# Attention and expert block: turning the outputs by 36 columns of the identity, GpSimd taking the normalising product and the gate preparations, and a ring of three PSUM banks from filling step -8

## The diff under test

The outputs are no longer transposed with all 128 columns of the identity: a product with 36 of them (9 of every 32) writes only the columns that are read, packed. The product of outputs and reciprocals moves from VectorE to GpSimd, into its step 2; the reciprocal stays. The gate preparations (the seven parts of `prepare`) move from VectorE's steps -12 to -6 to GpSimd's steps -16 to -10, with other instructions for the same values; their turns on TensorE move from steps -4 and -3 to -12 and -10, and the copy of the gate rows from VectorE to ScalarE. The ring of three banks begins at step -8 instead of -1.

```diff
         PIECES = {-22: ("proj", 4), -21: ("turn", 3), -20: ("proj", 5), -19: ("proj", 6), -16: ("proj", 7),
-                  -15: ("values", 2), -13: ("clear", 0), -4: ("gates", 0), -3: ("gate rows", 0)}
-        PREPARE = {-12: 0, -11: 1, -10: 2, -9: 3, -8: 4, -7: 5, -6: 6}
+                  -15: ("values", 2), -13: ("clear", 0), -12: ("gates", 0), -10: ("gate rows", 0)}
+        MISC_FREE = -9
+        PREPARE = {-16: 0, -15: 1, -14: 2, -13: 3, -12: 4, -11: 5, -10: 6}
...
-            return bank, past
-
-        RING_BANK, RING_PAST = ring_tables()
+            holder, prologue = {}, {}
+            for q in range(-LEAD_MA, 0):
+                exps = [(q, "exp", p) for p in range(QH) if q + LEAD_COL >= 0]
+                maxima = [(q, "max", pair) for pair, lead in ((0, LEAD_MA), (1, LEAD_MB)) if (q + lead) % KT == 0 and q + lead >= 0]
+                for item in exps[:2] + maxima + exps[2:]:
+                    at = bank[(q % STEPS, item[1], item[2])] if q >= RING_START else early_bank(item)
+                    prologue[item] = holder.get(at)
+                    holder[at] = item
+            return bank, past, prologue
+
+        def early_bank(item):
+            return 4 + item[2] % 2 if item[1] == "exp" else 7
+
+        RING_START = -8
+        RING_BANK, RING_PAST, RING_PROLOGUE = ring_tables()
 
         def ring_bank(q, kind, arg):
 
-            if q >= -1:
-                return RING_BANK[(q % STEPS, kind, arg)]
-            return 4 + arg % 2 if kind == "exp" else 7
+            return RING_BANK[(q % STEPS, kind, arg)] if q >= RING_START else early_bank((q, kind, arg))
...
-            past_q, past_kind, past_arg = RING_PAST[type(i) is int and i > 0][(q, kind, arg)]
-            eng.wait_ge(*ring_done(i, past_q, past_kind, past_arg))
+            past = RING_PROLOGUE[(q, kind, arg)] if q < 0 else RING_PAST[type(i) is int and i > 0][(q, kind, arg)]
+            if past:
+                eng.wait_ge(*ring_done(i, *past))
...
+            def prepare(n):
+
+                if n == 0:
+
+                    pool.wait_ge(s["mod_made"], 4)
+                    pool.tensor_scalar(sgn[:, :, :], mod[:, 2:6:3, :], 0.0, 2.0, ALU.is_ge, ALU.mult).then_inc(s["gates_made"], 1)
...
+                if n == 6:
+                    pool.wait_ge(s["gate_made"], 1 + E)
+                    pool.tensor_tensor(hit[:, :, :, :], hit[:, :, :, :],
+                                       ew[:, :, :].rearrange("p (o t) k -> p o t k", o=1).to_broadcast([P, E, CT, TOPK]),
+                                       ALU.mult).then_inc(s["gate_made"], 1)
+                    pool.wait_ge(s["gate_made"], 2 + E)
+                    pool.tensor_tensor(gate[:, :, :].rearrange("p t e -> p e t"), hit[:, :, :, 0], hit[:, :, :, 1], ALU.add).then_inc(s["gate_made"], 1)
+
+            def normalise(u_next, b, quad, half):
+
+                pool.wait_ge(s["o_rec_made"], u_next)
+                pool.tensor_tensor(heads[:, b, half, :, bass.ds(quad * QH * HD, QH * HD)].rearrange("p t (j d) -> p t j d", j=QH), o_raw[:, :, :, 0:HD],
+                                   o_rec[:, :, :].rearrange("p t (j o) -> p t j o", o=1).to_broadcast([P, CT, QH, HD]),
+                                   ALU.mult).then_inc(s["o_made"], 1)
...
+                if q in PREPARE:
+                    prepare(PREPARE[q])
+                if start_of(i, q - 2, 0):
+                    u, t, _ = stream(i, q - 2, 0)
+                    normalise(u + 1, i // 2, i % 2 * 2 + t // 2, t % 2)
...
-                src = ps[:, ring_bank(q, "out", h), 0:CH // 2].rearrange("p (t j w) -> p t j w", t=CT // 2, j=QH)
-                ac.activation(o_raw[:, h * CT // 2:(h + 1) * CT // 2, :, :], src[:, :, :, 0:VC], ACT.Copy).then_inc(s["o_copied"], 1)
+                src = ps[:, ring_bank(q, "out", h), 0:CT // 2 * QH * VC].rearrange("p (t j w) -> p t j w", t=CT // 2, j=QH)
+                ac.activation(o_raw[:, h * CT // 2:(h + 1) * CT // 2, :, :], src, ACT.Copy).then_inc(s["o_copied"], 1)
...
+                if piece == "gate rows":
+                    ac.wait_ge(s["gate_turned"], 1)
+                    ac.activation(gate_t[:, :], misc[0:E, :], ACT.Copy).then_inc(s["gate_t_sb"], 1)
...
+            def invert(u_next):
 
                 v.wait_ge(s["o_copied"], 2 * u_next)
+                if type(u_next) is not int or u_next > 1:
+                    v.wait_ge(s["o_made"], u_next - 1)
                 v.reciprocal(o_rec[:, :, :], o_raw[:, :, :, HD]).then_inc(s["o_rec_made"], 1)
...
-                if q < 0:
-                    if q == -1 and p == 1:
-                        pe.wait_ge(s["gate_t_sb"], 1)
-                    pe.wait_ge(s["exp_done"], XB * u + kt * QH + p + (2 if q == -1 and p == 0 else 1))
-                else:
-                    ring_free(pe, i, q, "exp", p)
+                if q == -LEAD_COL and p == 0:
+                    pe.wait_ge(s["exp_done"], 2)
+                ring_free(pe, i, q, "exp", p)
...
-                if q >= 0:
-                    ring_free(pe, i, q, "max", pair)
-                elif q == -1:
-                    pe.wait_ge(s["exp_done"], XB + 1 * QH + QH + 2)
-                elif v_next > 1 or pair > 0:
-                    pe.wait_ge(s["m_copied"], 2 * v_next - 2 + pair)
+                ring_free(pe, i, q, "max", pair)
+                if q == MISC_FREE:
+                    pe.wait_ge(s["gate_t_sb"], 1)
...
-                    mm = pe.transpose(ps[:, ring_bank(q, "out", h), t % 2 * P:(t % 2 + 1) * P], o_sb[:, t * P:(t + 1) * P], ident[:, :])
+                    dst = ps[:, ring_bank(q, "out", h), t % 2 * QH * VC:(t % 2 + 1) * QH * VC].rearrange("p (j w) -> p j w", j=QH)
+                    mm = pe.matmul(dst, o_sb[:, t * P:(t + 1) * P], ident[:, :].rearrange("p (j w) -> p j w", j=QH)[:, :, 0:VC],
+                                   start=True, stop=True)
...
```

More of the change, by code:

```diff
@@ L44, in adaln_block @@
     FT, TOPK = expert_indices.shape
-    assert FT == CH
+    assert FT == CH and TOPK == 2
     FB = FF // P
@@ L446, in low2 @@
                                    ALU.subtract).then_inc(s["part_low2"], 1)
+            def prepare(n):
+                if n == 0:
+                    pool.wait_ge(s["mod_made"], 4)
+                    pool.tensor_scalar(sgn[:, :, :], mod[:, 2:6:3, :], 0.0, 2.0, ALU.is_ge, ALU.mult).then_inc(s["gates_made"], 1)
+                    pool.wait_ge(s["gates_made"], 1)
+                    pool.tensor_scalar(sgn[:, :, :], sgn[:, :, :], -1.0, None, ALU.add).then_inc(s["gates_made"], 1)
+                if n == 1:
+                    pool.wait_ge(s["gates_made"], 2)
+                    pool.tensor_tensor(mag[:, :, :], sgn[:, :, :], mod[:, 2:6:3, :], ALU.mult).then_inc(s["gates_made"], 1)
+                    pool.wait_ge(s["gates_made"], 3)
+                    pool.tensor_scalar(mag[:, :, :], mag[:, :, :], 0.25, None, ALU.max).then_inc(s["gates_made"], 1)
+                    pool.wait_ge(s["gates_made"], 4)
+                    pool.tensor_tensor(mod[:, 2:6:3, :], sgn[:, :, :], mag[:, :, :], ALU.mult).then_inc(s["gates_made"], 1)
+                    pool.wait_ge(s["small_in"], 48)
+                    pool.wait_ge(s["gates_made"], 5)
+                    pool.tensor_scalar(gbb[:, :], mod[:, 5, :], bias_sb[:, 0:1], None, ALU.mult).then_inc(s["gbb_made"], 1)
+                if n == 2:
+                    pool.wait_ge(s["wo_in"], 16)
+                    for b in range(B):
+                        pool.tensor_scalar(wo_g[:, b, :], w_nat[:, 3, :], mod[:, 2, b:b + 1], None, ALU.mult).then_inc(s["wo_made"], 1)
+                if n == 3:
+                    pool.wait_ge(s["gbb_made"], 1)
+                    pool.wait_ge(s["ones_made"], 1)
+                    for b in range(B):
+                        pool.tensor_scalar(gbb_w[:, b, :], ones[:, :], gbb[:, b:b + 1], None, ALU.mult).then_inc(s["gbb_made"], 1)
+                    pool.tensor_copy(idx_f[:, :, :], idx_i[:, :, :]).then_inc(s["gate_made"], 1)
+                if n in (4, 5):
+                    pool.wait_ge(s["gate_made"], 1)
+                    for e in range((n - 4) * E // 2, (n - 3) * E // 2):
+                        pool.tensor_scalar(hit[:, e, :, :], idx_f[:, :, :], float(e), None, ALU.is_equal).then_inc(s["gate_made"], 1)
+                if n == 6:
[5 more added lines that the diff above has]
+                    pool.tensor_tensor(gate[:, :, :].rearrange("p t e -> p e t"), hit[:, :, :, 0], hit[:, :, :, 1], ALU.add).then_inc(s["gate_made"], 1)
@@ L705, in _ @@
             normalised(3)
[L706 to L741, removed]
@@ L748, in row_max @@
                                 AX.X, ALU.max, negate=True).then_inc(s["max_done"], 1)
-            def normalise(u_next, b, quad, half):
+            def invert(u_next):
                 v.wait_ge(s["o_copied"], 2 * u_next)
+                if type(u_next) is not int or u_next > 1:
+                    v.wait_ge(s["o_made"], u_next - 1)
```

(7 more changed lines are left out.)

## The computation

```python
mod = (_silu(L0_c) @ L0_wmod).reshape(L0_c.shape[0], 6, 1, -1)
sa, ca, ga, sb, cb, gb = (mod[:, 0], ..., mod[:, 5])
ga = (2 * (ga >= 0) - 1) * jnp.maximum(jnp.abs(ga), 0.25)   # gb alike
h = _layernorm(x, axis=-1) * (1 + ca) + sa                  # x: 2 x 1024 x 128, f32
# attention: 16 heads of 8 channels, softmax over 1024 keys
scores = jnp.einsum('bqhd,bkhd->bhqk', q, k) * scale
out = jnp.einsum('bhqk,bkhd->bqhd', softmax(scores), v)
x = x + ga * (out.reshape(B, S, D_MODEL) @ w_o.T)
h = _layernorm(x, axis=-1) * (1 + cb) + sb
# 8 experts of width 512, two per token, gelu, weighted sum, + bias
x = x + gb * ffn(h)
```

## Baseline

| | |
|---|---|
| median of 3 runs | 463.53 us |
| profiled execution | 465.91 us, span 464.0 us |
| PE busy | 425.4 us, 92% |
| DVE busy | 361.7 us, 78% (L747: 301.1 us, 256 of 1218 ns) |
| ACT busy | 332.6 us, 72% (L555: 271.0 us, 512 of 602 ns) |
| POOL busy | 30.3 us, 7% |
| chain that ended last, by engine | PE 59%, DVE 16%, issue 13%, ACT 7% |
| the chain's first lines | L969 19%, L747 14%, L917 14%, L937 9% |
| L956, PE, 128x128 | 64 of 299 ns |
| granted TensorE clock, 60 to 80 us / 80 to 100 us | 0.59 / 1.00 |

### One profiled run, no edit

One profiled execution on the slowest core, in us unless ns is written; L12 is line 12 of the kernel. 1 busy time (PEld: TensorE's weight loads), 2 busy tenths in 40 slices (PEclk: granted clock), 3 DMA queues, 4 the chain that ended last, 5 costly groups with the idle time before them and its releaser, 6 DMA issues.

```text
span 464.0 us, 8399 instructions
## 1 busy us (share of the span) xinstructions
PE 425.4 (92%) x2470; PEld 126.2 (27%) x2470; DVE 361.7 (78%) x465; ACT 332.6 (72%) x676; POOL 30.3 (7%) x95
## 2 busy tenths in 40 slices
PE   6597699999999999999999999999999999999996
PEld 6321211222222222222222222222222232344442
DVE  6878786889898998989898998989899814254333
ACT  1632266888897988888888988988888887633442
POOL 2014200310000000000000000000000000000000
PEclk8955757999999999999999999999999999999999
DMA  5483160002001000100010020002000420022220
GB/s 151 103 261 70 63 211 0 0 4 54 25 8 50 18 19 0 51 13 18 17 47 17 0 51 13 17 1 61 20 2 2 188 85 23 25 80 79 68 69 23
DMA packets 25578, 23.28 MB, mean 50 GB/s; under 512 B 3778, under 2 KB 22724, under 8 KB 25428
## 3 DMA queue, kind: packets, MB, share of 16 engines
q1 hardware_dynamic: 25120, 22.81, 16.7%
q10 hardware_dynamic: 436, 0.20, 0.2%
HBM read 14.30 MB, written 7.36 MB: 47 GB/s over the span
## 4 chain that ended last, share of the span: by engine, by line
PE 59%; DVE 16%; issue 13%; ACT 7%; DMA 2%; POOL 1%; DVEq 1%; ACTq 0%; SPq 0%; POOLq 0%
PE ps L969 19%; DVE negmax L747 14%; PE ps L917 14%; PE ps L937 9%; PE ps L1004 6%; PE ps L997 6%; ACT probs L555 6%; PE ps L877 2%; DMA w_nat<-in_L_attn_w_v_dram 1%; PE ps L989 1%; DMA k_buf<-k_rows 1%; DVE o_rec L753 1%; PE ps L882 1%; POOL resid L438 0%; ACT split L499 0%
## 5 line engine op out<-in xcount | busy, mean ns | idle before, releaser
L747 DVE TENSOR_REDUCE negmax<-ps 128x1 f32<-128x1024 f32 x256 | 301.1, 1218 | 33.4 <-PE ps L917 31.6
L555 ACT ACTIVATE probs<-ps 128x512 f32<-128x512 f32 x512 | 271.0, 602 | 55.4 <-PE ps L937 53.3
L937 PE MATMUL ps<-q_buf,k_buf 50*128 50x512 bf16 x512 | 170.0, 392 | 5.6 <-ACT probs L555 2.0
L917 PE MATMUL ps<-k_buf,q_buf 48*128 48x512 bf16 x512 | 156.1, 407 | 18.9 <-DVE negmax L747 15.4
L969 PE MATMUL ps<-probs,v_st 128*9 128x512 f32 x1024 | 136.2, 605 | 0.0
L917 PEld LDWEIGHTS ps<-k_buf,q_buf 48*128 48x128 bf16 x512 | 35.7, 95 | 160.5 <-DVE negmax L747 116.0
L937 PEld LDWEIGHTS ps<-q_buf,k_buf 50*128 50x128 bf16 x512 | 39.6, 93 | 61.2 <-ACT probs L555 52.3
L826 DVE TENSOR_TENSOR probs<-probs,gate_b 128x512 f32<-128x512 f32 x32 | 22.1, 692 | 30.2 <-ACT probs L597 30.2
L597 ACT ACTIVATE probs<-ps 128x512 f32<-128x512 f32 x32 | 18.9, 597 | 30.2 <-PE ps L997 30.2
L1004 PE MATMUL ps<-probs,w_sb 128*128 128x512 f32 x64 | 32.4, 593 | 0.6 <-DVE probs L826 0.6
L997 PE MATMUL ps<-h_t,w_sb 128*128 128x512 f32 x64 | 32.8, 594 | 0.0
(11 more groups left out here) (96 smaller groups left out, 160.5 us busy)
## 6 DMA issues: line engine op xcount, KB each, us to landing
w_sb<-in_L_ffn_w_dram SPq DMA_DIRECT2D x16, 256.0 KB, 2.8
q_buf<-q_rows SPq DMA_DIRECT2D x32, 96.0 KB, 2.1
k_buf<-k_rows SPq DMA_DIRECT2D x16, 192.0 KB, 3.2
gate_b<-gate_rows SPq DMA_DIRECT2D x1, 2048.0 KB, 7.2
q_rows<-split SPq DMA_DIRECT2D x3, 384.0 KB, 3.4
v_st<-v_all SPq DMA_DIRECT2D x8, 144.0 KB, 2.1
x_sb<-in_L_attn_x_dram SPq DMA_DIRECT2D x4, 256.0 KB, 4.9
q_buf<-mrow_sb SPq DMA_DIRECT2D x64, 2.0 KB
```

The lines of the kernel that those rows point to most:

```text
L555: ac.activation(probs[:, kt % PRING, COL_HEADS[p], :], ps[:, ring_bank(q, "exp", p), :], ACT.Exp, scale=SCALE).then_inc(s["exp_done"], 1)
L747: v.tensor_reduce(negmax[:, pair, par, t:t + 1], row_scores[m % 2].rearrange("p a k -> p (a k)"), AX.X, ALU.max, negate=True).then_inc(s[" ...
L917: mm = pe.matmul(row_scores[m % 2][:, a, :], q_buf[buf][rows, pair, t * P:(t + 1) * P], k_buf[buf // 2][rows, pair, a * 512:(a + 1) * 512] ...
L937: pe.matmul(ps[:, ring_bank(q, "exp", p), :], k_buf[buf // 2][rows, pair, kt * P:(kt + 1) * P], q_buf[buf][rows, pair, :], start=True, sto ...
```

## Measured

Slower: a run takes 1.1% more time than it did.

The changed kernel takes 469.38 us, the median of 4 runs (468.49 to 470.86); the kernel before took 463.67 us beside it. The ratio is 1.0111, with a 95% interval of 1.0083 to 1.0140: slower by 1.1%. The profiled execution took 469.33 us, its span is 467.5 us. From its page: the busy time of the engines, the chain by engine, and some of the costliest groups.

A forecast was written before the change was run, and what follows sets the result against it. Steady units were taken to set the time, bound by value product, column scores, exponential and freed ring bank. Units +4.6 us, filling -4, last unit's multiplication +0.2 made about +1 us: 464.5 us, range 457.5 to 470.

The forecast's parts named there:

- The blocked split: Steady units: GpSimd's split stands behind the multiplication, which waits for the reciprocal; about +0.33 us in 14 units, +4.6 us.
- the prediction's chain: Steady step: reciprocal ends at 227.49, turn starts near 228.7, next value product at about 230.25 instead of 229.78.
- what the freed VectorE gives back later in the unit: Later steps of a steady unit: freed VectorE returns some 0.1 us of the 0.47 lost.
- VectorE's gain: Steady units: moving the multiplication off VectorE saves it about 0.5 us a unit.
- strongest other outcome: Steady units: splits finish in time, units gain up to 0.45 us each, and the time is 454 us.
- The filling steps: Steps before the steady units: a third bank and earlier gate turns change the time by -4 us in sum.
- the number of steps that gain: Filling: six steps at full clock go from 2.87 to 2.38 us, giving 3.0; two at low clock about 0.6 each.
- the step with the gates' wait: End of the filling: the gates' wait before step -1 gives some 0.4 us.
- the price of moving the gate turns into steps at half clock: Filling: turned maxima and the gate turns moved into low-clock steps -12 and -10 cost about 0.6 us.
- The shorter turn: TensorE's turn of the outputs: the product with 36 columns frees TensorE time, off the path that sets the units' time.

## Afterwards

### Why the prediction was right on the direction of the units and wrong on the sizes

**The cause.** The change made the kernel slower, 469.38 us against 463.67, because GpSimd, which runs its program in order, now holds the multiplication of the outputs ahead of the split of the next maxima. The multiplication waits for VectorE's reciprocal, the split waits for the multiplication, and TensorE, which turns the split maxima, waits for the split: 11.4 us in 14 waits, against 1.2 us before. With the multiplication put one step later in GpSimd's program, behind the split, and nothing else changed, the kernel took 456.28 us. With that multiplication alone moved to GpSimd in the kernel before, it took 471.11 us against 463.91. The Trainium skill, PSUM — Partial Sum Buffer, section Engine vs sequencer instructions, states that GpSimd's queue is strict FIFO; the traces agree. With the split first, it started 1.3 us after VectorE began the maxima that it waits for (217.68 and 218.98 us), 2.7 us ahead of the reciprocal; with the multiplication first, it started 4.9 us after the same point (222.56 and 227.45), 0.89 us behind the reciprocal.

**The blocked split: right, its size too small.** The prediction had TensorE's turn of the maxima wait for reciprocal, multiplication and splits, and counted 0.33 us a unit over 14 units, 4.6 us. Measured were 0.54 to 0.59 us a unit (20.82 and 20.70 us became 21.36 and 21.29) and 7.4 us from the first to the last reciprocal. Two terms were small. The step between value products grew by 0.60 us, 2.91 to 3.51, instead of the 0.47 that the prediction's chain gives. That chain was nearly right: from the reciprocal's end to the turn it counted 1.21 us and the trace has 1.27, from the turn to the next value product it counted 1.55 and the trace has 1.62. The single hand-over from VectorE to GpSimd (reciprocal's end at 226.80, multiplication's start at 227.08) is 0.28 of the 1.27. The other term is what the freed VectorE gives back later in the unit, counted as 0.1 to 0.15 us: nearly nothing came, 0.60 in the step against 0.57 in the whole unit. Why it gave nothing back was not tested.

**VectorE's gain: right, and hidden.** The prediction put 0.5 us a unit on the freed VectorE and, as its strongest other outcome, 454 us if the splits came in time. VectorE's hole at the normalisation went from 0.72 us (227.25 to 227.97) to 0.16 (226.56 to 226.72). With the split ahead of the multiplication, units took 20.27 us and the kernel 456.28; with the multiplication back on VectorE and all else of the change kept, 463.41. The change had a gain of 0.5 us a unit and turned it into a loss of about as much by the place of one instruction.

**The filling steps: right in sign, less than half in size.** The prediction gave them 4 us. Between kernels with the multiplication on the same engine they gave, with all else of the change, 1.7 us (the multiplication alone moved cost a ratio of 1.0147, the whole change 1.0111) or 0.5 (the whole change with the multiplication back on VectorE, 463.41 against 463.91 us); the intervals of the two figures overlap. Two terms failed. The first is the number of steps that gain: the prediction had six at full clock, 3.0 us, and two at half clock, 1.2 us. In two traces with almost the same clock, one with the old filling and one with the new, the two steps behind step -8 took 5.74 and 5.73 us: no gain, at full clock and with three banks. Four steps gained 0.48 us each, 1.94 in all, and the step with the gates' wait 0.71 (3.28 to 2.57). The last one had three banks before as well and gained nothing (2.41 and 2.42).

The new code takes each filling step's bank from the table of the steady stretch, in which the steps -8 and -7 are the steps 0 and 1 of a unit and keep a place for turned outputs. The filling has no outputs to turn, but the place stays empty, and the steps last 2.87 and 2.86 us, as steps 0 and 1 do. The prediction names this place as the reason for the length of steps 0 and 1 and leaves it out of the filling's sum. No run tried the filling without the empty place.

The second term is the price of moving the gate turns into steps at half clock: set at about 0.6 us together with the turned maxima, the stretch from step -13 to step -9 alone grew by 1.15 us, 11.28 to 12.43, and two of the gates' groups of products took 1.22 and 1.01 us there against 0.71 and 0.60 at full clock. Together that is 2.65 us gained and 1.15 lost, 1.5 us by the traces. The longer turn of the last unit's outputs takes back some 0.4 (VectorE waits 3.15 us for them instead of 2.78), and what is left, about 1.1 us, lies between the two figures from the times. The parts of the filling were not put back one by one, so this sum rests on the traces.

**The shorter turn: wrong, without effect.** The prediction said that the product with 36 columns frees TensorE time. It takes more: 128 instructions of 283 ns where there were 64 transposes of 299, so 0.64 us for a half of a unit's outputs instead of 0.44. The prediction was right that this is off the path of a unit: with the transposes back the kernel took 469.44 us, with the product 469.38. Steps with a turned half took 2.86 us before the change and after it, and the prediction's reason is that the next column scores wait for the bank of the shared ring either way.

**The sum.** The forecast was 464.5 us, within 1% of the time before as the likeliest outcome, and slower by over 1% with a chance of 0.27. The measured 469.38 is slower by 1.1% and lies 0.6 us inside the upper end of the range, 457.5 to 470. The units' loss was short by 2.8 us and the filling's gain too large by 2.3 to 3.5, and both errors push the same way; together they are the 4.9 us that were missing, and a little over. The other outcome that the prediction named, 454 us if the splits came in time, is what one instruction's place decides: 456.28 us were measured for it.

### What to carry to other kernels

Before moving work to an idle engine, look at what that engine's program does next and who waits for it: 7% busy says nothing about latency. Place the moved instruction behind every short one that the critical engine waits for, and behind the time at which its own input is ready; here one step later was worth 13 us. TensorE work moved into a stretch at half clock costs more, here 1.7 times as much (1.22 us against 0.71), even if an engine seems to have room there. And when a schedule's table is used for another stretch, look for places that it keeps for work which that stretch doesn't have.

### What the runs showed of the hardware that was not expected

- A float32 product of a 128 x 128 stationary tile with 36 moving columns is dearer than a float32 transpose with 128: two instructions of 283 ns for each tile against one of 299, with two weight loads of 190 ns against one of 140. The columns hardly matter at this size: in the kernel before, two such products with 128 columns ran as four instructions of 300 ns (0.71 us), beside two transposes of 272 ns (0.38 us). The Trainium skill, TensorE: Matmul & The Clock Gate, section Terms, calls the transpose mode of trn2 "4× faster for FP32". The traces agree in direction, not in size: 0.38 us against 0.71 with 128 columns each.
- GpSimd multiplies 128 columns in 406 ns where VectorE took 291, and starts 0.28 us after VectorE's reciprocal ends. VectorE's maxima took 1216 ns in the mean against 1218 before, so no disturbance by GpSimd's longer program shows in them.
- A reciprocal of 16 columns costs VectorE 0.16 us between maxima, since its successor starts before its 0.24 us are over; the multiplication that needed its result made that 0.72.
- The time at which TensorE's clock goes from 0.50 to 1.00 in the filling moved by some 7 us (an estimate from the mean clocks of the stretches, 0.95 from 76 to 80 us and 0.86 from 68 to 72, puts it near 76.4 and 69.1 us) between executions of kernels with the same filling, so a difference of a few us in the filling of two single traces is not to be trusted.
